# Attention and a gated feed-forward network on eight cores: one line of 512 steps for all engines, weight loads issued by GpSimd

## The chip, the cores and the metric

One Trainium2 chip. The same program runs on 8 cores; each core has two of the 16 sequences and no core waits for another. The metric is device microseconds of the slowest core.

## The reference

Shapes: x is 16 x 2048 x 1024 float32. Cut to what is computed:

```python
xn = layernorm(x)
# attention, 16 heads of 64
K, Q, V = split(xn @ W_kqv.T, 3)
Q, K = rope(Q), rope(K)
scores = Q @ K.T / 8, causal;  probs = softmax(scores)
att = (probs @ V) @ W_o.T
# feed-forward ("ffn") with a token shift
x_prev = xn shifted by one token
xr = mu_r * xn + (1 - mu_r) * x_prev;  xk = mu_k * xn + (1 - mu_k) * x_prev
r = sigmoid(xr @ W_r.T);  k = square(relu(xk @ W_k.T))
out = x + att + r * (k @ W_v.T)
```

## The kernel before

The 2 x 2048 tokens of a core are cut into 8 blocks of 512 tokens (`NBLK = 8`). J = b % 4 is the place of block b in its sequence. Causal attention reaches 512(J+1) keys, so the four kinds of block, J0 to J3, do very different amounts of attention and the same amount of everything else. Activations lie with features on partitions.

For each block TensorE (`tensor`) runs two phases.

- **The dense phase**: `wo(b-1)`, the output projection of the block before (64 matmuls); `kqv(b)`, the K and Q projections (128 matmuls of 512 columns, line 444) and V (128 of 256 columns, line 456). VectorE multiplies each K and Q tile with the sine and cosine maps into `kcall`, `krot`, `qcall`, `qrot`, which share the tile `pt` with the transposed probabilities (`rope`, lines 611 to 616). GpSimd swaps and adds halves by accumulating DMAs (line 310). SyncE moves the results by DMA into `ktil` (line 246) and, twice over, into `qdup` (line 253).
- **The stage** (`stage(b)`): 64 steps and a few more. A step is one unit, 128 queries of one head. TensorE makes its scores (line 467; the causal mask is added by lines 471 and 472), VectorE takes the row maximum (`row_max`; J3 in two parts, lines 658 and 663), ScalarE the exponential (`soft`, lines 735, 739, 741) into `pbuf`. A DMA transpose issued by SyncE (line 266) brings the result into `pt`, and some steps later (`pv_start`, `LAG`) TensorE multiplies it with V (`pv`, line 513). The reciprocal row sums go VectorE, GpSimd (`rb`, line 347), DMA transpose (line 274), and VectorE multiplies them in (line 687). The 24 tiles of the ffn (r, k and v projections, line 490) lie spread over the stage, two steps each. The layer norm of block b+1 stands at its end (`ln_sum`, `ln_sq`, lines 405 and 412; VectorE lines 582 and 592 on whole 128x4096 tiles).

`stage(b)` on TensorE begins with waits for all K and Q moves, all of V and the mix, and `kqv(b)` waits for the layer norm of b. So the two phases alternate on every engine.

Order is fixed by hand in each engine's program. Weights are read in 28 groups of 512 KB for each block (`NGRP`), through `NSLOT = 5` buffers `wbuf`. At the start GpSimd casts each group from float32 to bfloat16 into the DRAM tensor `wtmp` (line 302). All 224 loads from `wtmp` (line 231) are issued by SyncE, in one in-order queue with the transposes and the moves. A load waits for the matmuls that used its slot before.

Of the kernel before, what the change touches and what calls it, by code (L numbers as in the profile page):

```python
# [15 lines left out]
C = 1024  # L16
# [7 lines left out]
NSLOT = 5  # L24
NGRP = 28

WORDER = list(range(12)) + list(range(16, 28)) + list(range(12, 16))
# [4 lines left out]
SQSTEP = (70, 66, 62, 61)  # L32
SUMSTEP = 57

UN = (8, 8, 4, 4)
# [32 lines left out]
def pv_start(b, s):  # L70
    J = b % NJ
    return (s + 1) * UN[J] - 1 + LAG[J]


def rec_step(b, s):
    return (s + 1) * UN[b % NJ] + 1


def nsteps(b):
    return pv_start(b, nsets(b) - 1) + DUR[b % NJ] + 1  # L80


def f_start(n):

    return 1 + n * 55 // 24


def f_end(n):
    return f_start(n) + 1


def f_bank(b, n):
    return (4, 5, 7)[n % 3] if b % NJ < 2 else 7


def f_ring(b):
    return 3 if b % NJ < 2 else 1


def ln_bank(b, which):  # L100

    return f_bank(max(b - 1, 0), 24 + which)


def build_program():
    nc = bass.Bass("TRN2", target_bir_lowering=False)
# [25 lines left out]
    f2 = sbuf("f2", [128, CH * 512], BF16)  # L132
    f3 = sbuf("f3", [128, CH * 512], BF16)
    attn = sbuf("attn", [128, CH * 512], BF16)
# [3 lines left out]
    tmp = [sbuf(f"tmp{i}", [128, 512], F32) for i in range(2)]  # L138
# [20 lines left out]
    for i, v in enumerate(CONST_VALS):  # L159
# [9 lines left out]
    f23 = f2[:].rearrange("p (c t) -> p c t", c=CH)  # L169
    f33 = f3[:].rearrange("p (c t) -> p c t", c=CH)  # L170
    f3w = f3[:].bitcast(F32)
    mean, msq, var, rstd = (f3w[:, 512 * i:512 * i + 512] for i in range(4))
    attn3 = attn[:].rearrange("p (c t) -> p c t", c=CH)

    kcall, krot, qcall, qrot = (pt[:][:, 4096 * i:4096 * i + 4096].rearrange("p (c t) -> p c t", c=CH)
                                for i in range(4))
    cmap, smap = mapblk[:][:, 0:512], mapblk[:][:, 512:1024]

    def p_slot(b, u):
        J = b % NJ  # L180
        return pbuf[:][:, 512 * (J + 1) * (u % NP[J]):512 * (J + 1) * (u % NP[J] + 1)]

    def pt_set(b, s):

        J = b % NJ
        nk, qh = 4 * J + 4, 64 * UN[J]
        sz = 2 * nk * qh
        i = s % NPT[J]
        return pt[:][:, sz * i:sz * i + sz].rearrange("p (j k q) -> p j k q", j=2, k=nk)


    d_cast = [sem(f"d_cast{i}") for i in range(NGRP)]
# [13 lines left out]

    def w_val(i):

        return 16 * (i // NSLOT + 1)

    def p_val(U):
        return 16 * (U // 6 + 1)


    def sync(e):
        def load(i):
            b, g = i // NGRP, i % NGRP
            if b == 0:
                e.wait_ge(d_cast[g], 16)
            if i >= NSLOT:  # L220
                pb, pg = (i - NSLOT) // NGRP, (i - NSLOT) % NGRP
                if pg < 8:
                    e.wait_ge(p_kq, 16 * pb + 2 * pg + 2)
                elif pg < 12:
                    e.wait_ge(p_v, 16 * pb + 4 * (pg - 8) + 4)
                elif pg < 24:
                    e.wait_ge(p_f, 24 * pb + 2 * (pg - 12) + 2)
                else:
                    e.wait_ge(p_wo, 8 * pb + 2 * (pg - 24) + 2)
                e.wait_ge(d_w[i % NSLOT], w_val(i - NSLOT))  # L230
            e.dma_start(out=wbuf[i % NSLOT][:], in_=wtmp_h[WORDER[g]]).then_inc(d_w[i % NSLOT], 16)

        def maps(b):
            if b > 0:
                e.wait_ge(v_kq, 16 * b)
# [6 lines left out]
        def k_moves(b):  # L242
            J = b % NJ
            e.wait_ge(d_kr, 128 * (b + 1))
            for par in range(2):
                e.dma_start(out=kt4[64 * (J % 2):64 * (J % 2) + 64, par::2, J // 2, :],
                            in_=krot[64 * par:64 * par + 64, :, :]).then_inc(d_km, 16)

        def q_moves(b):
            e.wait_ge(d_qr, 128 * (b + 1))  # L250
            for half in range(2):
                for par in range(2):
                    e.dma_start(out=qd3[64 * half:64 * half + 64, par::2, :],
                                in_=qrot[64 * par:64 * par + 64, :, :]).then_inc(d_qm, 16)

        def stage(b):
            J = b % NJ
            for st in range(nsteps(b)):
                if st < 64:
                    h, t, tl, j = unit(b, st)  # L260
                    s = st // UN[J]
                    kext = 512 * J + 128 * (t + 1)
                    e.wait_ge(a_exp, parts_before(b) + parts(b) * (st + 1))
                    if s >= NPT[J]:
                        e.wait_ge(p_pv, 2 * (sets_before(b) + s - NPT[J] + 1))
                    e.dma_start_transpose(out=pt_set(b, s)[:, j, 0:kext // 128, 128 * tl:128 * tl + 128],  # L266
                                          in_=p_slot(b, st)[:, 0:kext]).then_inc(d_p[(64 * b + st) % 6], 16)
                for s in range(nsets(b)):
                    if rec_step(b, s) + 1 == st:
                        S = sets_before(b) + s  # L270
                        e.wait_ge(g_rb, S + 1)
                        if S >= 2:
                            e.wait_ge(v_ev, S - 1)
                        e.dma_start_transpose(out=rr[S % 2][:][:, 0:64 * UN[J]].rearrange("p (t q) -> p t q", q=128),  # L274
                                              in_=rb[S % 2][:][:, 0:64 * UN[J]]).then_inc(d_r[S % 2], 16)
                for g in range(17, 29):
                    if f_end(2 * (g - 17) + 1) + 1 == st and NGRP * b + g < NGRP * NBLK:
                        load(NGRP * b + g)
                if st == 4 and b + 1 < NBLK:
                    maps(b + 1)  # L280

        maps(0)
        load(0)
        for b in range(NBLK):
            for g in range(1, 12):
                load(NGRP * b + g)
            k_moves(b)
            for g in range(12, 16):
                load(NGRP * b + g)
            q_moves(b)  # L290
            load(NGRP * b + 16)
            stage(b)
        e.wait_ge(d_y, 16 * NBLK)


    def gpsimd(e):
        srcs = [(wkqv_h, g) for g in range(12)] + [(h, g) for h in (wo_h, wr_h, wk_h, wv_h) for g in range(4)]

        def cast(g):
            h, col = srcs[WORDER[g]]  # L300
            src = h.rearrange("(c p) f -> p c f", p=128)[:, :, 256 * col:256 * col + 256]
            e.dma_start(out=wtmp_h[WORDER[g]].rearrange("p (c f) -> p c f", c=CH), in_=src).then_inc(d_cast[g], 16)

        def rope(b, first, call, rot, d_sem):

            for hf in range(2):
                e.wait_ge(v_kq, 16 * b + first + 4 * hf + 4)
                for blk in range(4):
                    o, i = 32 * blk, 32 * (blk ^ 1)
                    e.dma_start(out=rot[o:o + 32, 4 * hf:4 * hf + 4, :], in_=call[i:i + 32, 4 * hf:4 * hf + 4, :],  # L310
                                accum_op=OP.add).then_inc(d_sem, 16)

        def x_load(b):
            if b > 0:
                e.wait_ge(p_v, 16 * b)
                e.wait_ge(v_mix, b)
                e.wait_ge(d_x, 16 * b)
# [3 lines left out]
        def x_sq(b):  # L321
            e.wait_ge(d_x, 16 * (b + 1))
            if b > 0:
                e.wait_ge(p_f, 24 * b)
            for c in range(CH):
                e.tensor_tensor(out=f13[:, c, :], in0=xn3[:, c, 1:513], in1=xn3[:, c, 1:513], op=OP.mult
                                ).then_inc(g_sq, 1)
# [39 lines left out]
        for g in range(8):  # L367
            cast(g)
# [485 lines left out]
```

## Time and profile before

| | us |
|---|---|
| median of 3 runs | 2164.11 (2157.98 to 2186.76) |
| the profiled execution | 2175.36 |
| its span on the slowest core (core 5) | 2173.8 |
| spans of the 8 cores | 2144.8 to 2173.8 |

The span runs from the first to the last instruction of core 5. "Busy" counts computing instructions alone; PEld is TensorE's weight load, which overlaps its matmuls. The DMA share is the time that packets took on the core's 16 DMA engines, over 16 times the stretch; packets that overlap on an engine can bring it above 1. The granted clock is that of TensorE as a part of its full speed.

### The profile page before, as it was taken

The page shows a single profiled execution, that of the slowest core. Times are in us where ns is not written, and L with a number is a line of the kernel's source. Part 1 is how long each engine was busy: PE and PEld are TensorE (multiplying, and loading weights), DVE is VectorE, ACT ScalarE, POOL GpSimd, SP SyncE. Part 2 cuts the span into 40 slices and gives each one's busy share as a digit, 9 for nine tenths or more (in the row PEclk, how much of TensorE's full clock was granted, in tenths as well). Part 3 has the DMA queues.
Part 4 walks back from the last instruction along what each step waited for, and adds up shares of the span by engine and source line. Part 5 has one row for each costly group of instructions (what it writes and reads, how often), then busy time and mean ns, then how long its engine had stood idle before and what let it go on. Part 6 is the DMA issues. An engine that isn't in the chain of part 4 may idle for free.

```text
span 2173.8 us, 28713 instructions; the slowest of 8 cores (2144.8 to 2173.8 us)
## 1 busy us (share of the span) xinstructions
PE 1444.9 (66%) x8576; PEld 653.5 (30%) x8576; DVE 1175.5 (54%) x1632; ACT 812.6 (37%) x1568; POOL 371.1 (17%) x485
## 2 busy tenths in 40 slices
PE   4527685767577685677648777577857768566655
PEld 1312233223333233222224223322333323322222
DVE  4403463575466663666556245456746676456653
ACT  0014303641266403665421331265126640356542
POOL 4303311220111210010202130122111121001000
PEclk8768787998899786777769887899879989778777
DMA  9999968998999968888859656999789996789774
GB/s 133 194 168 167 156 179 176 181 175 159 203 181 191 172 175 178 169 151 158 145 99 247 129 118 179 197 182 181 182 193 177 192 172 175 170 149 175 139 140 105
DMA packets 716277, 364.76 MB, mean 168 GB/s; under 512 B 616784, under 2 KB 678240, under 8 KB 715104
## 3 DMA queue, kind: packets, MB, share of 16 engines
q1 hardware_dynamic: 669056, 297.89, 66.6%
q0 software_dynamic: 47072, 65.03, 19.2%
q8 instruction: 75, 1.23, 0.3%
q14 instruction: 74, 0.61, 0.1%
HBM read 184.56 MB, written 31.46 MB: 99 GB/s over the span
## 4 chain that ended last, share of the span: by engine, by line
DMA 28%; PE 27%; SPq 19%; issue 10%; DVE 8%; ACT 6%; POOL 1%; another core or an unknown queue 1%; DVEq 0%; ACTq 0%; POOLq 0%
DMA pt<-pbuf 13%; SPq L266 12%; PE ps L490 7%; DMA qdup<-pt 6%; PE ps L444 5%; PE ps L429 5%; PE ps L513 5%; DMA pt<-pt 4%; SPq L274 4%; PE ps L467 3%; DVE nm L653 2%; DMA wtmp<-wkqvt 2%; ACT pbuf L735 2%; DMA wtmp<-wrt 2%; DVE pt L614 2%
## 5 line engine op out<-in xcount | busy, mean ns | idle before, releaser
L653 DVE TENSOR_REDUCE nm<-ps 128x1 f32<-128x128 f32 (+11 forms) x384 | 389.0, 1020 | 474.9 <-PE ps L472 387.1
L467 PE MATMUL ps<-ktil,qdup 64*128 64x512 bf16 (+3 forms) x1280 | 286.7, 398 | 427.3 <-DMA qdup<-pt 181.8
L735 ACT ACTIVATE pbuf<-ps,nm 128x128 bf16<-128x128 f32 (+11 forms) x384 | 364.9, 953 | 458.7 <-DVE nm L653 333.0
L490 PE MATMUL ps<-f,wbuf 128*128 128x512 bf16 x1536 | 472.9, 425 | 47.7 <-POOL f L339 23.3
L513 PE MATMUL ps<-pt,vtok 128*64 128x256 bf16 (+2 forms) x2048 | 202.5, 340 | 186.2 <-DMA pt<-pbuf 161.0
L467 PEld LDWEIGHTS ps<-ktil,qdup 64*128 64x128 bf16 x1280 | 72.7, 96 | 719.5 <-issue 718.8
L444 PE MATMUL ps<-xn,wbuf 128*128 128x512 bf16 x1024 | 232.1, 388 | 24.7 <-DMA wbuf<-wtmp 12.5
L739 ACT ACTIVATE pbuf<-ps,nm 128x1024 bf16<-128x1024 f32 x128 | 142.5, 1113 | 244.0 <-DVE ps L663 243.4
L775 ACT ACTIVATE vtok<-ps 128x256 bf16<-128x256 f32 x128 | 49.1, 383 | 472.4 <-PE ps L456 472.4
L663 DVE TENSOR_SCALAR_CACHE_REDUCE ps<-ps,nm 128x640 f32<-128x640 f32 (+3 forms) x128 | 139.9, 1093 | 140.1 <-PE ps L467 80.0
L513 PEld LDWEIGHTS ps<-pt,vtok 128*64 128x64 bf16 x2048 | 126.0, 130 | 228.7 <-issue 216.1
L658 DVE TENSOR_REDUCE nm<-ps 128x1 f32<-128x1024 f32 x128 | 156.2, 1220 | 58.0 <-PE ps L467 57.4
L490 PEld LDWEIGHTS ps<-f,wbuf 128*128 128x128 bf16 x1536 | 117.0, 101 | 213.5 <-issue 125.3
L347 POOL CAST rb<-rec 128x256 bf16<-128x256 f32 (+1 forms) x96 | 51.6, 537 | 609.5 <-DVE rec L678 609.2
L444 PEld LDWEIGHTS ps<-xn,wbuf 128*128 128x128 bf16 x1024 | 101.2, 99 | 154.3 <-issue 36.0
L310 POOL DMA_DIRECT2D pt<-pt x128 | 100.9, 1199 | 184.3 <-DVE pt L612 104.1
L456 PE MATMUL ps<-wbuf,xn 128*128 128x256 bf16 x1024 | 116.4, 277 | 10.4 <-DMA wbuf<-wtmp 10.4
L429 PE MATMUL ps<-attn,wbuf 128*128 128x512 bf16 x512 | 120.9, 399 | 2.6 <-DVE attn L687 2.6
L741 ACT ACTIVATE pbuf<-ps,nm 128x640 bf16<-128x640 f32 (+3 forms) x128 | 121.0, 945 | 0.0
L471 PE MATMUL ps<-mtile,sel 64*128 64x128 bf16 x512 | 120.6, 236 | 0.0
L336 POOL TENSOR_SCALAR f<-tmp 128x512 bf16<-128x512 f32 x64 | 39.4, 616 | 455.3 <-ACT tmp L749 451.3
L456 PEld LDWEIGHTS ps<-wbuf,xn 128*128 128x128 bf16 x1024 | 101.7, 99 | 25.7 <-issue 11.2
(60 smaller groups left out, 1310.9 us busy)
## 6 DMA issues: line engine op xcount, KB each, us to landing
wbuf<-wtmp SPq DMA_DIRECT2D x224, 512.0 KB, 5.4
pt<-pt POOLq DMA_DIRECT2D x128, 128.0 KB, 7.3
qdup<-pt SPq DMA_DIRECT2D x32, 512.0 KB, 12.7
y<-f POOLq DMA_DIRECT2D x8, 2048.0 KB, 7.9
xn<-x POOLq DMA_DIRECT2D x8, 1024.0 KB, 13.2
ktil<-pt SPq DMA_DIRECT2D x16, 512.0 KB, 11.2
pt<-pbuf SPq DMA_TRANSPOSE x512, 4.1
f<-x POOLq DMA_DIRECT2D x16, 512.0 KB, 11.4
```

The lines of the kernel that those rows point to most:

```text
L266: e.dma_start_transpose(out=pt_set(b, s)[:, j, 0:kext // 128, 128 * tl:128 * tl + 128], in_=p_slot(b, st)[:, 0:kext]).then_inc(d_p[(64 * b ...
L429: mm = e.matmul(bank(fco % 4), wb3[i % NSLOT][:, dc, 128 * fc2:128 * fc2 + 128], attn3[:, dc, :], start=(dc == 0), stop=(dc == CH - 1))
L444: mm = e.matmul(bank(n % 4), wb3[i % NSLOT][:, ci, 128 * fc2:128 * fc2 + 128], xn3[:, ci, 1:513], start=(ci == 0), stop=(ci == CH - 1))
L456: mm = e.matmul(bank(m % 4)[:, 0:256], xn3[:, ci, 1 + 128 * tt:129 + 128 * tt], wb3[i % NSLOT][:, ci, :], start=(ci == 0), stop=(ci == CH ...
L467: mm = e.matmul(ps[:, co:co + N], qs, kt4[r:r + 64, h, chn // 2, 0:N], start=True, stop=not D)
L490: mm = e.matmul(bank(f_bank(b, n)), wb3[i % NSLOT][:, ci, 128 * fc2:128 * fc2 + 128], rhs[:, ci, :], start=(ci == 0), stop=(ci == CH - 1))
L513: mm = e.matmul(ps[64 * j:64 * j + 64, 512 * 6 + qs:512 * 6 + qh], vt3[:, kti, 64 * (h0 + j):64 * (h0 + j) + 64], pt_set(b, s)[:, j, kti, ...
L653: e.tensor_reduce(out=nm[:, u:u + 1], in_=ps[:, co:co + kext], axis=AX.X, op=OP.max, negate=True).then_inc(v_max, 1)
L658: e.tensor_reduce(out=nm0[:, u:u + 1], in_=ps[:, c0:c0 + 1024], axis=AX.X, op=OP.max, negate=True).then_inc(v_max, 1)
L663: e.tensor_scalar(out=ps[:, c1:c1 + k1], in0=ps[:, c1:c1 + k1], scalar1=-1.0, scalar2=nm0[:, u:u + 1], op0=OP.mult, op1=OP.min, accum_out= ...
L735: e.activation(P[:, 0:kext], ps[:, co:co + kext], AF.Exp, bias=nm[:, u:u + 1], scale=1.0, accum_out=l0[:, u:u + 1]).then_inc(a_exp, 1)
L739: e.activation(P[:, 0:1024], ps[:, c0:c0 + 1024], AF.Exp, bias=nm[:, u:u + 1], scale=1.0, accum_out=l0[:, u:u + 1]).then_inc(a_exp, 1)
```

## The change

The alternation of phases goes. All five engines walk one line of steps, `for g in range(FIRST, LAST)` with `FIRST, LAST = -21, 64 * NBLK + 14`; step g = 64b + u has unit u of block b. A list `FILL` places each dense tile ("filler", 8 matmuls of 512 columns or 16 of 256) in a step of its own: 58 fillers in the 64 steps of a block (50 in block 0, 44 in block 7), 14 ahead of step 0 and 8 behind step 511.

```diff
+NSLOT = 4
+def fillers():
+    order = [("K", 4, 8), ("V", 4, 8), ("r", 0, 2), ("O", 0, 4), ("Q", 4, 8), ("O", 4, 8), ("r", 2, 6), ("s", 0, 1),
+             ("r", 6, 8), ("k", 0, 4), ("q", 0, 1), ("k", 4, 8), ("K", 0, 4), ("v", 0, 2), ("V", 0, 4), ("v", 2, 4),
+             ("Q", 0, 4), ("v", 4, 8)]
...
+            if kind == "O":
+                fb = b - 1
+            elif kind in "sq" or (kind in "KVQ" and lo == 0):
+                fb = b + 1
...
+                st = j * 16 // 15
```

s and q are the two sums of the layer norm. So steps 0 to 22 of a block hold the second halves of its own K, V and Q and the output projection of the block before; steps 27 to 56 hold the layer norm and the first halves of K, V, Q of the block behind; r, k, v of its own lie between.

```diff
     def tensor(e):
+        for g in range(FIRST, LAST):
...
+                if u % 32 == 0:
+                    e.wait_ge(d_km[u // 32], 32 * (b + 1))
+                    e.wait_ge(d_qm[u // 32], 64 * (b + 1))
...
+                score_wait(b, u, 0)
...
+            for S in range(len(SETS)):
+                if PVS[S] <= g < PVS[S] + DUR[SETS[S][0] % NJ]:
+                    pv(S, g - PVS[S])
+            if g in AT:
+                filler(AT[g], 0)
+            if live and J == 3:
+                score_wait(b, u, 1)
+                scores(b, u, (2, 3), 2 * ((2 * u + 1) % 3))
+            if g in AT:
+                filler(AT[g], 1)
```

Moves and loads go to GpSimd; SyncE keeps the transposes, the maps and the 28 stores of fresh weights:

```diff
     def gpsimd(e):
+        def load_cast(w):
...
+            wait_slot(e, w)
+            e.dma_start(out=wb3[w % NSLOT], in_=src).then_inc(d_wc[w % NSLOT], 16)
+        def load(w):
...
+            wait_slot(e, w)
+            e.wait_ge(d_ws[first % NSLOT], 16 * stores_on(first))
+            e.dma_start(out=wbuf[w % NSLOT][:], in_=wtmp_h[GROUP[w]]).then_inc(d_w[w % NSLOT], 16)
...
+                    if step_of("K", b, 4 * half + 3) + 1 == g:
+                        swap_add(b, "K", half)
+                    if step_of("K", b, 4 * half + 3) + 4 == g:
+                        k_moves(b, half)
+                    if step_of("Q", b, 4 * half + 3) + 1 == g:
+                        swap_add(b, "Q", half)
+                        if half == 1 and b < LASTB:
+                            x_load(b + 1)
+                    if step_of("Q", b, 4 * half + 3) + 4 == g:
+                        q_moves(b, half)
```

A fresh group is cast straight from the float32 weights into its slot, used there, and stored to `wtmp` by SyncE (`keep`) for the later blocks. Of the 224 loads 28 are such. `load_step(w)` puts load w in the step behind the last filler that used its slot, which is 6 steps or more ahead of its own first filler. K and Q moves come in halves of 8 heads (32 and 64 DMAs of half the size, for 16 and 32), and rope works in a buffer of its own, `rt`, of 4 tiles; it also holds the statistics of the layer norm. `f2` is doubled, `attn` has 10 tiles for 8, `tmp` is single, and the scratch for GpSimd's DMA descriptors is set to 8192 bytes a partition. VectorE centers and normalizes tile by tile (8 + 8 instructions of 128x512 for one + one of 128x4096). V tiles leave PSUM in pairs (8 instructions of 512 columns for 16 of 256 a block, ScalarE). The first units of a block no longer wait for the last fillers of the block before; `units_over` and `sets_over` give the waits where the rings of two kinds of block overlap. Scores, maxima, exponentials, transposes and P times V keep their number and size.

## Rows read from the trace of the kernel before

**Rows 1.** The cores: span and granted clock of the slowest.

```profile
core 5: 2173.8 us, clock 0.819
```

**Rows 2.** The page, busy times and the DMA share in 40 slices.

```profile
PE 1444.9 (66%) x8576; PEld 653.5 (30%) x8576; DVE 1175.5 (54%) x1632; ACT 812.6 (37%) x1568; POOL 371.1 (17%) x485
...
DMA  9999968998999968888859656999789996789774
```

**Rows 3.** Windows: length, busy (count) by engine, clock, DMA share, GB/s.

```profile
0.00:154.00 154.00, 58.70 (x272) 29.55 (x272) 45.64 (x71) 8.68 (x19) 41.84 (x54) 0.75 1.09 173
154.00:287.00 133.00, 90.93 (x471) 34.61 (x471) 52.23 (x94) 48.61 (x148) 38.04 (x43) 0.80 0.95 144
...
365.00:512.00 147.00, 98.34 (x592) 36.76 (x592) 85.62 (x92) 77.48 (x148) 27.80 (x34) 0.87 0.97 154
...
1207.00:1326.00 119.00, 88.05 (x463) 33.73 (x461) 49.82 (x92) 48.90 (x148) 27.74 (x34) 0.83 0.58 120
1326.00:1405.00 79.00, 57.88 (x328) 31.82 (x326) 41.44 (x68) 6.13 (x16) 14.10 (x18) 0.87 0.88 213
1405.00:1543.00 138.00, 101.98 (x600) 37.64 (x596) 86.87 (x94) 77.56 (x148) 28.21 (x34) 0.89 0.91 164
1543.00:1618.00 75.00, 54.65 (x317) 30.61 (x316) 38.84 (x65) 6.13 (x16) 14.15 (x18) 0.90 0.91 224
1618.00:1805.00 187.00, 126.33 (x878) 58.27 (x877) 120.29 (x109) 105.57 (x148) 29.18 (x42) 0.85 0.90 166
1805.00:1880.00 75.00, 58.52 (x334) 32.04 (x330) 39.76 (x67) 6.13 (x16) 13.12 (x17) 0.89 0.83 211
1880.00:2149.00 269.00, 166.72 (x1050) 68.41 (x1050) 159.65 (x247) 147.33 (x273) 21.37 (x34) 0.74 0.78 143
2149.00:2174.00 25.00, 13.84 (x64) 6.08 (x62) 5.96 (x9) 0.00 (x0) 0.57 (x1) 0.83 0.21 85
```

**Rows 4.** DMA queues: packets, MB, share; and issues: count, size, us to landing.

```profile
q1 hardware_dynamic: 669056, 297.89, 66.6%
q0 software_dynamic: 47072, 65.03, 19.2%
...
wbuf<-wtmp SPq DMA_DIRECT2D x224, 512.0 KB, 5.4
pt<-pt POOLq DMA_DIRECT2D x128, 128.0 KB, 7.3
...
qdup<-pt SPq DMA_DIRECT2D x32, 512.0 KB, 12.7
...
wtmp<-wkqvt POOLq DMA_DIRECT2D x12, 512.0 KB, 34.4
```

**Rows 5.** Waits in the window 1405 to 1543, then in 1880 to 2149.

```profile
PE ps L467 <- DMA qdup<-pt: 21.1, 1, 21.1
```

```profile
PE ps L513 <- DMA pt<-pbuf: 40.4, 14, 8.7
```

**Rows 6.** Groups of instructions: the parts of a J3 unit, and one projection's matmuls.

```profile
L444 PE MATMUL ps<-xn,wbuf 128*128 128x512 bf16 x1024 | 232.1, 388 | 24.7 <-DMA wbuf<-wtmp 12.5 <-DVE xn L595 12.2
...
L658 DVE TENSOR_REDUCE nm<-ps 128x1 f32<-128x1024 f32 x128 | 156.2, 1220 | 58.0 <-PE ps L467 57.4
L739 ACT ACTIVATE pbuf<-ps,nm 128x1024 bf16<-128x1024 f32 x128 | 142.5, 1113 | 244.0 <-DVE ps L663 243.4 <-issue 0.3
L663 DVE TENSOR_SCALAR_CACHE_REDUCE ps<-ps,nm 128x640 f32<-128x640 f32 (+3 forms) x128 | 139.9, 1093 | 140.1 <-PE ps L467 80.0 <-PE ps L472 57.0 <-DVE nm L658 0.2
```

**Rows 7.** Groups of instructions: what GpSimd spends on issuing a DMA.

```profile
L310 POOL DMA_DIRECT2D pt<-pt x128 | 100.9, 1199 | 184.3 <-DVE pt L612 104.1 <-DVE pt L616 73.7 <-issue 6.5
...
L364 POOL DMA_DIRECT2D y<-f x8 | 4.5, 567 | 173.7 <-DVE f L603 173.7
```

**Rows 8.** The chain that ended last: one dense phase of 72 matmuls.

```profile
1555.30 15.71 PE ps L444 x72
```

More of the change, by code:

```diff
@@ L23 @@
 NBLK = BSEQ * NJ
-NSLOT = 5
+NSLOT = 4
 NGRP = 28
-WORDER = list(range(12)) + list(range(16, 28)) + list(range(12, 16))
+LASTB = NBLK - 1
 NP = (6, 6, 4, 3)
@@ L67, in unit @@
     return 2 * (s // 2) + r % 2, 2 * (s % 2) + r // 2, r // 2, r % 2
-def pv_start(b, s):
-    J = b % NJ
[L72 to L102, printed above, removed]
+SETS = [(b, s) for b in range(NBLK) for s in range(nsets(b))]
@@ new lines, in sets_over, with p_off, units_over @@
+def sets_over(b, s):
+    lo, sz = pt_off(b, s)
+    if s >= NPT[b % NJ]:
+        return sets_before(b) + s - NPT[b % NJ] + 1
+    need = 0
+    for t in range(nsets(b - 1) if b else 0):
+        o, z = pt_off(b - 1, t)
+        if o < lo + sz and lo < o + z:
+            need = sets_before(b - 1) + t + 1
+    return need
+def p_off(b, u):
+    J = b % NJ
+    return 512 * (J + 1) * (u % NP[J]), 512 * (J + 1)
+def units_over(b, u):
+    J = b % NJ
+    if u >= NP[J]:
+        return [64 * b + u - NP[J]]
+    lo, sz = p_off(b, u)
+    out = []
+    if b:
+        for t in range(64 - NP[(b - 1) % NJ], 64):
+            o, z = p_off(b - 1, t)
+            if o < lo + sz and lo < o + z:
+                out.append(64 * (b - 1) + t)
+    return out
@@ new lines, with step_of, by_act, evac_count @@
+FILL = fillers()
+INDEX = {f[1:]: i for i, f in enumerate(FILL)}
+AT = {f[0]: i for i, f in enumerate(FILL)}
+assert len(AT) == len(FILL)
+def step_of(kind, b, n):
+    return FILL[INDEX[kind, b, n]][0]
+def by_act(kind):
+    return kind in "rkV"
+def evac_count(i):
+    a = by_act(FILL[i][1])
+    return sum(1 for f in FILL[:i + 1] if by_act(f[1]) == a)
+def fill_banks():
+    out, k = [], 0
+    for st, kind, b, n in FILL:
+        if st < 0 or (st // 64) % NJ < 2 or st >= 64 * NBLK:
+            out.append((4, 5, 7)[k % 3])
+            k += 1
+        else:
+            out.append(7)
+    return out
@@ new lines, with stream_pos, stream_end, stores_on @@
+BANK = fill_banks()
+WBASE = {"K": 0, "Q": 4, "V": 8, "O": 12, "r": 16, "k": 20, "v": 24}
+STREAM = [i for i, f in enumerate(FILL) if f[1] not in "sq" and f[3] % 2 == 0]
+GROUP = [WBASE[FILL[i][1]] + FILL[i][3] // 2 for i in STREAM]
+FRESH = [g not in GROUP[:w] for w, g in enumerate(GROUP)]
+def stream_pos(kind, b, n):
+    return STREAM.index(INDEX[kind, b, n - n % 2])
+def stream_end(w):
+    st, kind, b, n = FILL[STREAM[w]]
+    return INDEX[kind, b, n + 1]
+def stores_on(w):
+    return sum(1 for v in range(w % NSLOT, w + 1, NSLOT) if FRESH[v])
@@ L212, in p_val, with wait_slot @@
         return 16 * (U // 6 + 1)
-    def sync(e):
[L216 to L231, printed above, removed]
+    def wait_slot(e, w):
+        if w >= NSLOT:
+            e.wait_ge(p_fl, stream_end(w - NSLOT) + 1)
+            wait_weights(e, w - NSLOT)
+            if stores_on(w - NSLOT):
+                e.wait_ge(d_ws[w % NSLOT], 16 * stores_on(w - NSLOT))
@@ L240, in maps, with p_turn @@
                         ).then_inc(d_map, 16)
-        def k_moves(b):
+        def p_turn(b, u):
             J = b % NJ
[L244 to L254, printed above, removed]
@@ L256, in stage @@
-        def stage(b):
-            J = b % NJ
[L258 to L292, printed above, removed]
+            h, t, tl, j = unit(b, u)
+            s, U = u // UN[J], 64 * b + u
+            kext = 512 * J + 128 * (t + 1)
+            e.wait_ge(a_exp, parts_before(b) + parts(b) * (u + 1))
@@ L293, in sync @@
+        for g in range(FIRST, LAST):
+            for w in range(len(STREAM)):
+                if FILL[STREAM[w]][0] == g and FRESH[w]:
+                    keep(w)
+            if g == FIRST:
+                maps(0)
+            if 0 <= g < 64 * LASTB and g % 64 == 22:
+                maps(g // 64 + 1)
+            if 0 <= g < 64 * NBLK:
+                p_turn(g // 64, g % 64)
+            for S in range(len(SETS)):
+                if rec_step(S) + 1 == g:
+                    r_turn(S)
         e.wait_ge(d_y, 16 * NBLK)
@@ L297, in gpsimd @@
         srcs = [(wkqv_h, g) for g in range(12)] + [(h, g) for h in (wo_h, wr_h, wk_h, wv_h) for g in range(4)]
-        def cast(g):
-            h, col = srcs[WORDER[g]]
+        def load_cast(w):
+            h, col = srcs[GROUP[w]]
             src = h.rearrange("(c p) f -> p c f", p=128)[:, :, 256 * col:256 * col + 256]
[L302 to L311, printed above, removed]
+            wait_slot(e, w)
+            e.dma_start(out=wb3[w % NSLOT], in_=src).then_inc(d_wc[w % NSLOT], 16)
@@ new lines, in load, with swap_add @@
+        def load(w):
+            first = GROUP.index(GROUP[w])
+            wait_slot(e, w)
+            e.wait_ge(d_ws[first % NSLOT], 16 * stores_on(first))
+            e.dma_start(out=wbuf[w % NSLOT][:], in_=wtmp_h[GROUP[w]]).then_inc(d_w[w % NSLOT], 16)
+        def swap_add(b, kind, half):
+            e.wait_ge(v_fl, evac(kind, b, 4 * half + 3))
+            for blk in range(4):
+                o, i = 32 * blk, 32 * (blk ^ 1)
+                e.dma_start(out=rot[o:o + 32], in_=call[i:i + 32], accum_op=OP.add).then_inc(d_rope, 16)
@@ new lines, in k_moves, with q_moves @@
+        def k_moves(b, half):
+            J, h0 = b % NJ, 8 * half
+            e.wait_ge(d_rope, 64 * (4 * b + 2 * half + 1))
+            if b and J == 0:
+                e.wait_ge(p_qk, chunks_before(b) - (0 if half else 4 * 32))
+            for par in range(2):
+                e.dma_start(out=kt4[64 * (J % 2):64 * (J % 2) + 64, h0 + par:h0 + 8:2, J // 2, :],
+                            in_=rot[64 * par:64 * par + 64]).then_inc(d_km[half], 16)
+        def q_moves(b, half):
+            h0 = 8 * half
+            e.wait_ge(d_rope, 64 * (4 * b + 2 * half + 2))
+            if b:
+                e.wait_ge(p_qk, chunks_before(b) - (0 if half else (b - 1) % NJ * 32 + 32))
+            for dup in range(2):
+                for par in range(2):
+                    e.dma_start(out=qd3[64 * dup:64 * dup + 64, h0 + par:h0 + 8:2, :],
+                                in_=rot[64 * par:64 * par + 64]).then_inc(d_qm[half], 16)
@@ new lines, in gate, with residual @@
+        def gate(kind, b, n):
+            e.wait_ge(a_fl, evac(kind, b, n))
+            if kind == "r":
+                e.wait_ge(v_mixk, 8 * b + n + 1)
+                e.tensor_scalar(out=f33[:, n, :], in0=tmp[:], scalar1=0.5, scalar2=0.5,
+                                op0=OP.mult, op1=OP.add).then_inc(g_f, 1)
+            else:
+                e.tensor_tensor(out=f13[:, n, :], in0=f13[:, n, :], in1=f13[:, n, :], op=OP.mult).then_inc(g_f, 1)
+        def residual(b):
+            e.wait_ge(v_fl, evac("v", b, 7))
+            for half in range(2):
+                e.dma_start(out=f2[b % 2][:][:, 2048 * half:2048 * half + 2048],
+                            in_=x_h[b // NJ, b % NJ][:, 2048 * half:2048 * half + 2048],
+                            accum_op=OP.add).then_inc(d_res, 16)
@@ L712, in vector @@
-        ln_1(0)
-        ln_2(0)
-        for b in range(NBLK):
-            if b > 0:
-                wo(b - 1)
-            kqv(b)
-            stage(b)
-        wo(NBLK - 1)
+        for g in range(FIRST, LAST):
+            if 0 <= g < 64 * NBLK:
+                row_max(g // 64, g % 64)
+            for S in range(len(SETS)):
+                if PVS[S] + DUR[SETS[S][0] % NJ] == g:
+                    attn_out(S)
+            for b in range(NBLK):
+                for c in range(CH):
+                    if cent_step(b, c) == g:
+                        center(b, c)
+                    if mul_step(b, c) == g:
+                        normalize(b, c)
+            if g in AT and not by_act(FILL[AT[g]][1]):
+                take(AT[g])
+            for S in range(len(SETS)):
+                if rec_step(S) == g:
+                    recip(S)
+            for b in range(NBLK):
+                for n in range(CH):
+                    if 64 * b - 6 + n // 2 == g:
+                        diff(b, n)
+                for n in range(CH):
+                    if 64 * b - 3 + n // 2 == g:
+                        mix_r(b, n)
+                    if 64 * b + 1 + n == g:
+                        mix_k(b, n)
```

672 lines of the change are left out of this document (343 added, 329 removed).

## The prediction

> **What bounds the kernel now.** I read the cores first: core 5 sets the time, 2173.8 us at a clock of 0.819 [rows 1]. Then the page [rows 2]: TensorE is busy for 66%, VectorE 54%, ScalarE 37%, GpSimd 17%. No computing engine is near its limit, but the line of DMA slices is mostly eights and nines, and the two queues add up to 86% of 16 engines [rows 4]. That average hides two kinds of stretch, so the windows by phase decide [rows 3]. A dense phase takes 75 to 79 us: TensorE works through it, then waits. In block 5 the first scores wait 21.1 us for the Q moves [rows 5]. The stage takes 119 us in J0, 138 in J1, 187 in J2, 269 in J3 (blocks 4 to 7). The DMA engines are nearly full in J1 and J2 (0.91, 0.90), less so in J3 (0.78) and little in J0 (0.58). So two things cost time: seven alternations, with some 20 us of idle TensorE each, and DMA work, which is full in half of the stages already.
>
> **The sum.** The change leaves the bytes of transposes, weights and activations as they are; it spreads the dense work over the steps. So I add, for each kind of block, what each resource is busy in stage and dense phase, and let the largest stand for the time. All from rows 3:
>
> DMA, share times length. Dense phases: 0.88 x 79, 0.91 x 75, 0.83 x 75 = 70, 68, 62; I take 68. Stages: 0.58 x 119 = 69; 0.91 x 138 = 126; 0.90 x 187 = 168; 0.78 x 269 = 210. A block then needs 137 (J0), 194 (J1), 236 (J2), 278 us (J3).
>
> TensorE: 57 + 88 = 145; 57 + 102 = 159; 57 + 126 = 183; 57 + 167 = 224. VectorE, 39 and the stage: 89, 126, 160, 199. GpSimd stays low (below).
>
> J1 and J2 are then DMA-bound: 194 and 236. They were 138 + 79 = 217 and 187 + 75 = 262. In J0 TensorE's 145 us leads; at 64 steps that is 2.3 us each. The Q moves of the first half are issued in step 60 of the block before and the scores of step 0 wait for them: 4 x 2.3 = 9 us of cover against a landing of 12.7 [rows 4], so some 4 us are left over and J0 takes 150. J3 has a chain of its own: part 2 of the maximum (1.09), part 1 of the exponential (1.11), scores, and the accumulator reads and hand-overs, with the first maximum of 1.22 on VectorE beside them [rows 6]; the stage shows the pace, 269 / 67 = 4.0 us a step, of which 40.4 us in all are TensorE's waits for transposes [rows 5]. A full filler is 8 matmuls of 15.71 / 72 = 0.22 us [rows 8], 1.75 us, where a step had half of one. I take 285 us, a little over the DMA's 278, for it was 269 + 75.
>
> 150 + 194 + 236 + 285 = 865, twice 1730.
>
> The start: now 154 us pass before the first scores, at a DMA share of 1.09 [rows 3], because 17 of 28 casts stand ahead of them. The other 11 lie in stage 0: 0.95 x 133 = 126 us of DMA against the 69 of block 4, so a cast costs (126 - 69) / 11 = 5.2 us of all DMA engines. The change needs 6 groups ahead of step 0 and prefetches 4 more. The first cast lands late (34.4 us in the median [rows 4]); behind it come the layer norm, K, V, Q, the rope adds and the moves (7.3 and 12.7). I take 100 us to step 0. The 18 casts left are 94 us of DMA in block 0, where J0 has 13 spare: + 80.
>
> The end: P times V of the last set, 64 output matmuls (14 us) and the store; now 25 us behind the stage [rows 3], I take 30. Block 7 has no next block to prepare: about half a dense phase of DMA (30 us) less, so the chain of J3 alone rules: - 20.
>
> **GpSimd and SyncE.** GpSimd gains 196 loads from `wtmp` and 96 moves. Loads by SyncE don't show what GpSimd takes for one. Its nearest rows: 567 ns for y, also 128 long rows, and 1199 ns for a rope add of 128 short ones [rows 7]. I take 0.7 for a load, 1.2 for a move: 137 + 115 = 252 us, on a GpSimd that is busy 371: 623, a third of the span, so nothing in throughput; at the upper end 350. Below nothing is possible too: SyncE loses its loads, so a transpose no longer queues behind one that waits for a slot. What is not free is the order. Behind a waiting GpSimd instruction stand the weight loads, the squares for the ffn, and `widen`, for which SyncE's transpose of the reciprocals waits, and behind that the next transposes of P, and behind these ScalarE. `k_moves` and `q_moves` wait for rope adds issued 3 steps before: 7 us in J0 against 7.3 to land plus four issues. The loads themselves have 6 steps of cover, 14 us in J0, against 5.4 from SyncE or 12.7 as slow as a move. I take 2 or 3 us of stall for each of 4 moves in J0 and J1: + 20, in a range of 0 to 80. If that cover is gone, a rival below begins.
>
> VectorE's split layer norm (16 instructions for 2) and the V pairs on ScalarE lie beside DMA-bound steps: nothing, and up to 5 us a block, if VectorE led. The doubled buffers remove waits for y and the residual that now cost little.
>
> Here a rule of the Trainium skill speaks against the change. The rows show that issuing costs GpSimd 0.57 us in quiet and 1.20 us in the mean beside VectorE's rope multiplies [rows 7]. The page "SBUF — State Buffer" (section "SBUF: two separate sides") says that VectorE in a mode that takes the port pair it shares with GpSimd locks GpSimd out of writing DMA descriptors, and that the remedy is to issue from SyncE or ScalarE. The 0.6 us between those rows would fit it; by it all 292 new issues would cost 0.6 us more, 175 us of GpSimd, still beside other work.
>
> Sum: 1730 + 100 + 80 + 30 - 20 + 20 = 1940 us of span. The profiled execution is 1.6 us longer than its span; its 2175.4 stands 0.5% above the median of the runs, 2164.1. Scaled to the median: (1940 + 1.6) x 0.995 = 1932, I say **1935**.
>
> **Rivals.**
>
> A. The DMA share is stretched by queueing and isn't demand. For: the same J1 stage shows 0.97 x 147 = 143 us in block 1 and 126 in block 5; the shares pass 1. Against: GB/s are nearly the same (154, 164) where the share is full, and a full share goes with late transposes. Then TensorE and the J3 chain rule: 150, 165, 200, 262, twice 777 = 1554, with 100 + 50 + 30 + 20: **1755**.
>
> B. The engines hold each other in the single line. ScalarE takes a tile before the next exponential, VectorE before the next maximum, TensorE stands at each filler's bank and at both halves of the moves. For: in J3, chain and filler add up rather than overlap. Against: rings of 2 to 4 units give slack in the other blocks. Priced at 0.3 us on each of the 448 steps behind block 0, 134 us: **2070**. About a third of this case lies within 2% of before.
>
> C. Slower: weights arrive late. A slot is freed, GpSimd gets to the load, it lands behind rope adds, x and moves in the same in-order queue, and is used. With 4 slots (5 before) and 28 loads a block, a block lasts at least 7 turns of a slot. At a turn of 22 us nothing changes in J1 (7 x 22 = 154). For: 4 slots for 5; casts land in 34.4 us; GpSimd's queue also waits for rope adds. Against: loads land in 5.4 us, moves in 12.7, and two fillers use a slot for 5 us. It decides from 7 turns = 229 us, a turn of 33 us: J0 and J1 then cost 2 x (79 + 35) = 228 us more, and the gain is gone. At a turn of 36, blocks of 252: 2 x (102 + 58 + 16) = 352 more, **2290**.
>
> D. It doesn't do what it says: boundaries still drain. Each block's step 0 waits for moves issued four steps before. If each of 7 still costs the 21 us of [rows 5]: + 147, about 2080; I count it with B.
>
> **How the numbers follow.** The forecast 1935 has 0.50: the DMA share is full over whole stages, and that can't be packed away. A has 0.20, B with D 0.18, C 0.12. The range is 1770 to 2150: below it lies about half of A, above it a fifth of B and most of C, together 2 in 10; it also holds the 0 to 80 us of GpSimd's stalls. Faster by over 2% (what a measurement of this kernel can tell, here below 2121): 0.50 + 0.20 + 0.13 = 0.83. Within 2% 0.07 (B's rest and the low edge of C). Slower 0.10.
>
> **What would show it.** Right: no window of 10 us or more without scores behind step 0; DMA share of 0.9 and more throughout J1 and J2; blocks of 150, 194, 236, 285 us; first scores near 100 us; block 0 near 230; TensorE's total wait for weights under 50 us; GpSimd busy near 620. Wrong: DMA share under 0.8 with blocks of J1 near 165 (A); J1 to J3 long while the DMA share is low and the waits of maximum, exponential and scores lead (B); TensorE waiting for `wbuf` and equal block lengths from J0 to J2 (C); a wait for `qdup` of over 10 us at each block start (D).

## The result, and the profile after

The changed kernel takes 2302.93 us in the median (2272.61 to 2318.35, 4 runs) against 2161.05; the ratio is 1.058, 95% interval [1.0493, 1.0668]. It is slower; I had forecast 1935 and faster. Some executions, whatever the kernel, are slower, most of them with half of the cores at a lower clock; the ratios and all times below leave such executions out, which puts the changed kernel at 2286 us (three runs) for its 2302.93.

The page after, busy times, DMA slices and queues:

```profile
span 2291.5 us, 31107 instructions; the slowest of 8 cores (2202.4 to 2291.5 us)
...
PE 1439.7 (63%) x8576; PEld 638.8 (28%) x8576; DVE 1220.8 (53%) x1744; ACT 798.2 (35%) x1504; POOL 548.1 (24%) x777
...
DMA  8899999899997999987899979979999799988885
...
q1 hardware_dynamic: 615488, 169.95, 52.0%
q0 software_dynamic: 82976, 192.98, 44.2%
```

Against [rows 2, 4]: the bytes are the same, 365 MB, and the DMA share is now full from end to end. But 52.0 + 44.2 = 96.2% of 2291 is 2204 us of all DMA engines, where 85.8% of 2174 was 1865. The same bytes took 339 us more. TensorE is busy for 63% of the span, where it was 66%.

The packets themselves took longer. Both traces have 589,824 packets of 256 bytes, at least five in six of them from the transposes of P; their mean goes from 24.2 to 30.0 ns, which over 16 engines is some 210 of the 339 us.

Windows by block, from one block's first transpose to that of the next (columns as in [rows 3]):

```profile
0.00:91.00 91.00, 32.70 (x149) 15.69 (x150) 32.37 (x59) 5.12 (x8) 31.85 (x42) 0.75 0.84 145
...
292.00:567.00 275.00, 167.81 (x934) 70.52 (x933) 138.75 (x183) 83.21 (x159) 69.84 (x94) 0.82 1.10 156
567.00:862.00 295.00, 183.03 (x1190) 86.92 (x1189) 164.74 (x187) 109.63 (x158) 65.95 (x98) 0.84 1.00 161
862.00:1224.00 362.00, 225.35 (x1401) 96.46 (x1399) 211.63 (x332) 151.75 (x283) 67.36 (x100) 0.79 0.90 156
1224.00:1398.00 174.00, 137.24 (x773) 62.17 (x770) 95.71 (x168) 54.26 (x156) 66.30 (x92) 0.89 0.95 174
```

Block 1 (J1) takes 275 us, block 2 (J2) 295, block 3 (J3) 362, block 4 (J0) 174. In [rows 3] block 5, also J1, took 138 + 79 = 217 with its dense phase. The share is 0.90 to 1.10, and only 156 to 174 GB/s move, where the dense phases moved 211 to 224.

Where it went shows first in the waits for transposes and moves (total, times, longest), and then in the transposes themselves (SyncE, duration of the issue in ns and us to landing, min/median/max):

```profile
ACT pbuf L883 <- DMA pt<-pbuf: 189.7, 27, 33.2
...
PE ps L626 <- DMA qdup<-rt: 109.0, 7, 21.5
...
ACT pbuf L887 <- DMA pt<-pbuf: 81.7, 6, 34.1
```

```profile
L394 SPq DMA_TRANSPOSE pt<-pbuf x512: 1095/1513/32822, 91.3 to 2256.8; - x171
...
DMA to landing us min/median/max: 2.2/5.2/42.7
```

The same view of the kernel before, with the waits of ScalarE for its transposes:

```profile
L266 SPq DMA_TRANSPOSE pt<-pbuf x512: 1083/1398/10882, 155.9 to 2140.9; - x171
...
  ACT pbuf L735: 124.1, 52
...
DMA to landing us min/median/max: 2.2/4.1/21.3
```

The median issue is hardly longer, the median landing by 1.1 us. The slowest transpose took 43 us for 21, and SyncE was held at one issue for 33 us. ScalarE stands for want of a free `pbuf` for 190 + 82 us, where it stood for 124.

One such hold, at the end of block 2: three windows, then SyncE, GpSimd and ScalarE in order of time:

```profile
800.00:825.00 25.00, 18.44 (x133) 8.62 (x132) 18.84 (x25) 11.08 (x16) 5.24 (x8) 0.99 1.11 169
825.00:860.00 35.00, 9.08 (x45) 3.48 (x42) 14.71 (x20) 3.60 (x5) 5.24 (x8) 0.60 1.17 115
860.00:870.00 10.00, 7.62 (x32) 2.49 (x34) 6.04 (x11) 4.48 (x9) 1.26 (x2) 0.55 0.94 168
```

```profile
821.69 25.50 SPq L394 DMA_TRANSPOSE pt<-pbuf  x4
847.34 10.03 SPq L403 DMA_TRANSPOSE rr<-rb  x1
...
825.12 2.51 POOL L460 DMA_DIRECT2D qdup<-rt  x4 [9.05 <-DMA rt<-rt]
827.60 0.57 POOL L435 DMA_DIRECT2D wbuf<-wtmp  x1
...
828.49 1.86 POOL L500 DMA_DIRECT2D f<-x  x2
...
859.67 1.11 ACT L887 ACTIVATE pbuf<-ps,nm 128x1024 bf16<-128x1024 f32 x1 [24.15 <-DMA pt<-pbuf]
```

GpSimd issues four Q moves, a weight load and the two halves of the residual in some 5 us; all go into GpSimd's queue, and none waits for a transpose. The DMA share rises to 1.17 while the rate falls to 115 GB/s, four transposes of P hold SyncE for 25.50 us, one of the reciprocals for another 10.03, and ScalarE waits 24.15 us. TensorE is busy for 9 of 35 us and its granted clock is 0.60 in the mean of the stretch. Such a place is at the end of most blocks, and another near steps 18 to 26, where x is loaded and y stored.

### The profile page after: what moved, and what is told of

Its sections match the earlier page's. It is cut to its first block, busy times and chain, and to the rows that moved or that the text cites. A ratio compares the mean times of both kernels' runs of the same rounds, so it can differ in the third digit from the quotient of the medians.

```text
span 2291.5 us, 31107 instructions; the slowest of 8 cores (2202.4 to 2291.5 us)
## 1 busy us (share of the span) xinstructions
PE 1439.7 (63%) x8576; PEld 638.8 (28%) x8576; DVE 1220.8 (53%) x1744; ACT 798.2 (35%) x1504; POOL 548.1 (24%) x777
## 3 DMA queue, kind: packets, MB, share of 16 engines
q0 software_dynamic: 82976, 192.98, 44.2%
## 4 chain that ended last, share of the span: by engine, by line
DMA 27%; PE 26%; SPq 20%; issue 9%; DVE 9%; ACT 5%; POOL 3%; DVEq 0%; POOLq 0%; ACTq 0%
SPq L394 17%; PE ps L614 17%; DMA pt<-pbuf 17%; DMA rr<-rb 4%; PE ps L626 3%; PE ps L670 3%; DMA rt<-rt 2%; PE ps L602 2%; DMA wtmp<-wbuf 2%; DVE nm L803 2%; SPq L403 2%; POOL f L475 1%; ACT pbuf L887 1%; DVE xn L721 1%; ACT pbuf L889 1%
## 5 line engine op out<-in xcount | busy, mean ns | idle before, releaser
L614 PE MATMUL ps<-f,wbuf 128*128 128x512 bf16 x1536 | 416.7, 414 | 79.8 <-ACT tmp L906 45.7
L614 PE MATMUL ps<-xn,wbuf 128*128 128x512 bf16 x1024 | 291.1, 430 | 73.8 <-DVE rt L759 24.5
L670 PE MATMUL ps<-pt,vtok 128*64 128x256 bf16 (+2 forms) x2048 | 184.9, 314 | 197.6 <-DMA pt<-pbuf 189.8
L435 POOL DMA_DIRECT2D wbuf<-wtmp x196 | 117.5, 600 | 518.4 <-PE ps L614 428.4
L614 PEld LDWEIGHTS ps<-f,wbuf 128*128 128x128 bf16 x1536 | 139.4, 103 | 273.2 <-issue 153.1
L670 PEld LDWEIGHTS ps<-pt,vtok 128*64 128x64 bf16 x2048 | 109.8, 120 | 233.4 <-issue 221.1
L614 PE MATMUL ps<-attn,wbuf 128*128 128x512 bf16 x512 | 140.3, 420 | 51.1 <-DVE f L764 38.7
L840 DVE TENSOR_TENSOR attn<-ps,rr 128x256 bf16<-128x256 f32 (+1 forms) x96 | 48.8, 508 | 198.0 <-DMA rr<-rb 191.2
L906 ACT ACTIVATE tmp<-ps 128x512 f32<-128x512 f32 x64 | 38.2, 597 | 241.7 <-POOL f L492 148.2
L442 POOL DMA_DIRECT2D rt<-rt x128 | 102.9, 1216 | 15.0 <-DVE rt L754 8.9
## 6 DMA issues: line engine op xcount, KB each, us to landing
xn<-x POOLq DMA_DIRECT2D x8, 1024.0 KB, 17.6
```

Source lines behind the costliest of these rows:

```text
L614: mm = e.matmul(out, wb[:, ci, 128 * fc2:128 * fc2 + 128], rhs, start=(ci == 0), stop=(ci == CH - 1))
L670: mm = e.matmul(ps[64 * j:64 * j + 64, 512 * 6 + qs:512 * 6 + qh], vt3[:, kti, 64 * (h0 + j):64 * (h0 + j) + 64], pt_set(b, s)[:, j, kti, ...
```

## The experiments

Times are medians; ratios are to the kernel before on the same chip. Differences from the changed kernel are from 2286. They are differences of times; taken from the ratios, which allow for the chip, they come out up to 17 us otherwise. Where a number of gaps is given, it counts the gaps of over 8 us between the starts of two transposes of P in the trace: 39 in the changed kernel, 521 us in all.

**Which traffic holds the transposes.** The first two take one kind of it away, beside two that look at the weights.

```diff
 # e1_no_residual; the same for the source
-e.dma_start(out=f2[b % 2][:][:, 2048 * half:2048 * half + 2048],
+e.dma_start(out=f2[b % 2][:][:, 2048 * half:2048 * half + 16],
```

> Leaves out all but 16 of 2048 columns of each residual accumulate from x (the output lacks x there); its waits stay. Theory H (holding): in the changed kernel a float32 transfer by GpSimd beside the transposes holds them for 20 to 40 us, and the residual in step 61 is one of two such places in each block. Then the gaps of over 8 us between transposes at steps 60 to 63 go (now 14 to 34 us in blocks 1 to 6) and 100 to 170 us of 2300 go: 2130 to 2200. Theory K (coupling of the engines, my rival B): the residual is a bystander, the gap comes from the Q moves and the block boundary: the time stays at 2280 to 2310.

2223.26 us, ratio 1.030 [1.0195, 1.0405]: 63 us less, short of the 100 to 170 that H wanted. Of the gaps at steps 61 to 63, which six blocks had, one block still has one, as H had it; 37 gaps are left, 406 us.

```diff
 # e2_no_x_y
+n = 512 if b == 0 else 16
-e.dma_start(out=xn3[:, :, 1:513], ...
+e.dma_start(out=xn3[:, :, 1:1 + n], ...
+n = 4096 if b == LASTB else 16
-e.dma_start(out=y_h[b // NJ, b % NJ], in_=f2[b % 2][:]) ...
+e.dma_start(out=y_h[b // NJ, b % NJ][:, 0:n], in_=f2[b % 2][:][:, 0:n]) ...
```

> Leaves out all but 16 of 512 columns of every x tile from block 1 on and all but 16 columns of every stored row of y up to block 6; waits stay. Theory H: the second place is steps 18 to 26, where x is loaded and y is stored; the gaps of 10 to 22 us there go and 100 to 150 us are saved: 2150 to 2200. Theory K: those gaps belong to the Q moves of the second half and to the layer norm, and stay: 2280 to 2310.

2237.64 us, ratio 1.0367 [1.0288, 1.0445]: 48 us less, half of the least that H wanted, and 38 gaps are left, 450 us. So x, y and residual are real costs, and not the main one.

```diff
 # e3_sync_loads: load(w) moves from gpsimd(e) to sync(e)
+for w in range(NSLOT, len(STREAM)):
+    if load_step(w) == g and not FRESH[w]:
+        load(w)
```

> The same line of steps; the 196 loads from wtmp are issued by SyncE, in the same steps, in one queue with the transposes; the 28 casts stay on GpSimd. Theory H says that the float32 transfers hold the transposes whoever issues the weights: within 3% of 2300. Rival W (the weight loads in GpSimd's queue share the DMA engines with the transposes, packet by packet, and that is what costs): 2130 to 2200, and the landing of a transpose goes from 5.2 us back to about 4.1.

2113.98 us, ratio 0.9809 [0.9751, 0.9868]. The same loads in the same steps, issued by SyncE, give back 172 us. H falls as the main cause. W named the right place, but the time is 16 us under its range. The single line is then 1.9% faster than the kernel before, just under the 2% that I take for clear. The blocks in its windows:

```profile
289.00:514.00 225.00, 154.33 (x906) 66.84 (x906) 132.04 (x177) 82.12 (x155) 57.22 (x69) 0.86 1.12 185
514.00:781.00 267.00, 179.39 (x1191) 85.66 (x1192) 160.34 (x188) 110.81 (x160) 53.29 (x72) 0.87 1.03 179
781.00:1128.00 347.00, 214.23 (x1389) 93.80 (x1389) 208.26 (x333) 151.53 (x282) 52.36 (x72) 0.83 0.96 164
1128.00:1311.00 183.00, 143.82 (x807) 64.98 (x803) 96.37 (x175) 54.57 (x157) 53.18 (x64) 0.88 0.87 170
```

Block 1 goes from 275 to 225, block 2 from 295 to 267, block 3 from 362 to 347; block 4 from 174 to 183. The share stays about full, and the rate in block 1 is 185 for 156 GB/s. The median landing of a transpose, 4.8 us, did not come back to 4.1 as W had it, and the mean of the 256-byte packets is 28.1 ns, between 24.2 and 30.0. 27 gaps are left, 362 us.

```diff
 # e4_no_reloads
-e.dma_start(out=wbuf[w % NSLOT][:], in_=wtmp_h[GROUP[w]])
+e.dma_start(out=wbuf[w % NSLOT][:][:, 0:16], in_=wtmp_h[GROUP[w]][:, 0:16])
```

> Leaves out all but 16 of 2048 columns of the 196 reloads of weights (so the products from block 1 on are of old weights); all waits and steps stay. It takes away 100 MB of 365. Theory H: the median step gets shorter a little, the long holds shrink but stay, 2050 to 2150. Rival W: the holds go too and the time falls under 1900. Theory K (engines hold each other): hardly anything, over 2200.

2061.08 us, in one run, so without an interval. That is in H's range of 2050 to 2150, and W's "under 1900" is missed by far: the long holds stay, as H had it (one transpose took 38.2 us to land; 27 gaps, 334 us). Without the 100 MB of reloads the kernel gains 225 us, and 172 of these also come back by putting the loads in SyncE's queue. There they cost some 50 us, as far as one run tells.

**What the line costs by itself.**

```diff
 # e5_small_transposes
-e.dma_start_transpose(out=pt_set(b, s)[:, j, 0:kext // 128, 128 * tl:128 * tl + 128],
-                      in_=p_slot(b, u)[:, 0:kext])
+e.dma_start_transpose(out=pt_set(b, s)[:, j, 0:1, 128 * tl:128 * tl + 128],
+                      in_=p_slot(b, u)[:, 0:128])
```

> The changed kernel, but each of the 512 transposes moves only the first 128 of its 128 to 2048 columns (so P times V works on zeros and leftovers); a memset of the tile they write is added at the start. Weights, x, y, moves and all waits stay. Theory K (the engines hold each other in the single line, whatever the DMA does): 2150 to 2300. Theory T (the line runs at the pace of the transposes, and everything else that moves costs by slowing them): under 1900, with TensorE's 1440 us of matmuls and the J3 chain as the next bound, 1750 to 1850.

1922.97 us, ratio 0.8853 [0.8765, 0.8942]: outside both ranges, nearer to T. The bytes of the transposes cost 363 us here. 19 gaps are left, 214 us, so not every gap in the changed kernel is a transpose held by traffic. Two lines of its page:

```profile
PE 1384.0 (72%) x8576; PEld 624.0 (32%) x8576; DVE 1238.3 (64%) x1745; ACT 796.9 (41%) x1504; POOL 549.9 (29%) x777
...
DMA  6889898937573454551447957694747256443113
```

The DMA engines are about half busy behind block 0, and it still takes 1923.

```diff
 # e11_small_sync: e5 with load(w) in sync(e), as in e3
```

> The changed kernel with transposes of 128 columns (as in the run of small transposes, 1923) and the reloads by SyncE. If the issuer matters only through the transposes' bytes, it makes no difference here: 1900 to 1940. If GpSimd's own order or issue time costs 190 us by itself, it falls to about 1750 to 1850.

1895.85 us, ratio 0.8760 [0.8699, 0.882], 4 us under the range. With small transposes the issuer makes 27 us, and the intervals overlap; with full ones it makes 172. So it is not GpSimd's order and issue time that cost the most, but the meeting of the loads with the bytes of the transposes.

```diff
 # e12_little_traffic: e1, e2, e4 and e5 together
```

> The changed kernel with almost no DMA traffic behind block 0: transposes of 128 columns, reloads of 16 of 2048 columns, residual of 16 columns, x (from block 1) of 16 columns a tile and y (up to block 6) of 16 columns a row; moves, rope adds, casts of block 0 and every wait stay. If the 1923 of small transposes is still a matter of traffic, it falls by 100 us or more, under 1820. If it is the pace of the engines in the single line, it stays between 1850 and 1920; that would mean that my sum, which gave TensorE alone 145 to 224 us a block, left out what the hand-overs cost.

1809.38 us, ratio 0.8313 [0.8203, 0.8423]. Another 114 us go, just past the bound I had set for traffic. TensorE and the DMA slices:

```profile
PE 1344.3 (74%) x8441; PEld 619.3 (34%) x8576; DVE 1237.6 (69%) x1745; ACT 797.5 (44%) x1504; POOL 553.4 (31%) x777
...
DMA  7879787802423123030213523242324022220001
```

Behind block 0 the DMA engines are mostly idle, and no engine is above 74%: some 1810 us is what the engines' own work, their hand-overs, the block boundaries, the start with its casts and the end need together. No run takes these apart. The runs stack up: 1809, + 114 for reloads, x, y and residual, + 363 for the transposes' bytes beside them = 2286. With SyncE's loads the last term is 2114 - 1896 = 218.

**A queue of its own, or GpSimd.**

```diff
 # e7_scalar_loads: load(w) moves to scalar(e), behind soft() of the step
```

> The 196 reloads are issued by ScalarE instead of GpSimd, in the same steps: a queue of their own, but one fed by hardware. If what costs 190 us is that the weights no longer stand in one queue with the transposes, it stays at 2250 to 2310. If it is GpSimd's way of issuing or GpSimd's order, it falls to the 2114 of the loads by SyncE, at most 2150.

2261.66 us, ratio 1.0432 [1.0346, 1.0519]. It stays on the side of GpSimd: 24 us of the 172 come back, not clear of the noise, and 148 don't. Its transposes:

```profile
L394 SPq DMA_TRANSPOSE pt<-pbuf x512: 1095/1555/25592, 92.9 to 2214.2; - x171
...
DMA to landing us min/median/max: 2.2/5.1/49.3
```

The slowest landing is as late as with GpSimd, and the mean 256-byte packet takes 30.8 ns. What matters in the main is that the loads are no longer in line with the transposes. ScalarE's loads also stand ahead of its next exponential, so part of the 148 may be its own: its trace shows 40 + 6 us of waits for the stores of fresh weights, which its loads need, and none that is put down to a slot.

```diff
 # e9_old_gpsimd_loads: before.py, reloads of blocks 1 to 7 in gpsimd(e), with semaphores d_wp
+for g in range(1, 5):                  # ahead of y_store(b - 1)
+    load(NGRP * b + g)
+load(NGRP * b + k)                     # two ahead of each half of rope()
+load(NGRP * b + k + 1)
+for g in range(13, 17):                # ahead of x_load(b + 1)
+    load(NGRP * b + g)
...
+for g in range(17, 29):                # in the stage, in the steps where SyncE had them
+    if f_end(2 * (g - 17) + 1) + 1 == st and NGRP <= NGRP * b + g < NGRP * NBLK:
+        load(NGRP * b + g)
```

> The kernel before, in its two phases, with only the issuer changed: the 196 reloads of blocks 1 to 7 are issued by GpSimd, in the places of its program that answer to SyncE's. 12 of 28 loads a block lie beside transposes there, where the changed kernel has all 28. If a load in a queue of its own costs by slowing transposes (190 us for 196 loads, about 1 us each), 84 loads cost 80 us: 2220 to 2260. If the cost came from GpSimd's order in the single line alone, it stays at 2150 to 2190.

2191.35 us, ratio 1.0145 [1.0096, 1.0193]: in the old kernel the issuer alone costs some 30 us. That is more than nothing and under the 54 to 94 that I had expected; it is at the upper edge of the other theory, 2150 to 2190. So this run decides for neither. A price per load doesn't carry over from one schedule to the other. That the old kernel has holes in which to catch up is my reading, not shown.

**Toward a better version.**

```diff
 # e8_spread (GpSimd's loads) and e6_sync_loads_spread (SyncE's)
+for n in range(CH):
+    if step_of("v", b, 7) + 1 + n == g:
+        residual(b, n)                 # 512 columns each; was 2 x 2048 at once
+    if b < LASTB and step_of("Q", b, 7) + 1 + n == g:
+        x_load(b + 1, n)
+    if step_of("O", b, n) + 1 == g:
+        y_store(b, n)
```

> The changed kernel with reloads by GpSimd, and x, residual and y cut into 8 pieces, one a step. Burst: 2303 less 100 to 150, so 2150 to 2200. Bytes: 2270 to 2310.

> Reloads by SyncE (2114), and x, the residual and y cut into 8 pieces of 512 columns each, one a step. If it is the burst that holds the transposes, the gaps over 8 us shrink and 50 to 120 us go: 2000 to 2060. If it is the bytes, the same time is lost in more steps: 2090 to 2130.

e8: 2262.32 us, ratio 1.0402 [1.0302, 1.0501]; e6: 2082.04 us, ratio 0.9583 [0.9515, 0.9651]. They gain 24 and 32 us (39 and 49 by the ratios). The interval of e8 touches that of the changed kernel, that of e6 is clear of e3; both lie between the expectations of burst and of bytes. In e8 the longest issue of a transpose falls from 32.8 to 17.6 us and the time follows by no more than that, so the tail alone is not what costs. 28 gaps, 301 us, are left in e6.

```diff
 # e10_sync_moves: e6, with k_moves and q_moves in sync(e) behind p_turn() of the step
```

> Reloads by SyncE and x, residual, y in pieces (2082), and now the 96 moves of K and Q by SyncE too, so that only what must cast or accumulate is left to GpSimd. One queue for the plain transfers is cheaper by the same rule: 12.6 + 12.6 MB of moves against 100 MB of reloads would give 190 x 25 / 100 = 50 us, so 2020 to 2060. Rival: SyncE now waits for the rope adds with the transposes behind it, 4 times a block, and the time rises to 2090 to 2150.

2059.14 us, ratio 0.9518 [0.949, 0.9546], 4.8% faster than the kernel before; of 2020 to 2060 it reaches the upper end. Over e6 it gains 23 us (14 by the ratios), and the two intervals overlap a little: that SyncE's waits for the rope adds cost less than the moves did in the other queue is likely, not shown. Its transposes:

```profile
L419 SPq DMA_TRANSPOSE pt<-pbuf x512: 1095/1562/10855, 93.7 to 2024.6; - x171
...
DMA to landing us min/median/max: 2.2/5.1/19.2
```

The tail is back to that of the kernel before: 19.2 us at most to land for 42.7, 10.9 us at most in issue for 32.8, while the medians are those of the changed kernel. The pieces did most of it; e6 already has 25.7 and 17.9. The mean 256-byte packet takes 25.9 ns.

## Why the prediction was wrong

- **The alternation goes**: right in the main. Scores follow through all 512 steps, the first transpose comes at 91 us (100 forecast), block 0 takes 201 us (230). But my sign "no window of 10 us or more without scores" did not come: TensorE waits for `qdup` seven times, 15.6 us in the mean.
- **The sum over DMA shares** is the first step that failed, as I put it: "all from rows 3: DMA, share times length". I read a share as a demand that adds up. It is the time that packets take, and the same bytes took 339 us more in other company. The sign I had named for being right, a share of 0.9 and more in J1 and J2, came true (1.10, 1.00) with blocks of 275 and 295 us for 194 and 236. A full share did not tell my case from a worse one; the rate in GB/s would have. With SyncE's loads the same blocks still take 225 and 267. J3, which I had put down to its own chain, took 362 and 311 us for 285 and 265.
- **"GpSimd and SyncE ... + 20, in a range of 0 to 80"** is the second: moving the reloads out of the transposes' queue costs 172 us (e3). I had looked for the cost in GpSimd's time and order. There it wasn't: a load took GpSimd 0.60 us (0.7 estimated), a move 0.64 or 0.65 (1.2), and it is busy 548 us for 623. I even booked a gain, "a transpose no longer queues behind one that waits for a slot". Queueing with them was the cheaper way. Of the 351 us between forecast and measurement these 172 go with the queue of the reloads, and 179 are still there with SyncE's loads.
- The rule of the Trainium skill that I weighed ("SBUF — State Buffer", section "SBUF: two separate sides"), that VectorE can keep GpSimd from writing descriptors: 0.60 us in the mean and 1.74 at most over 196 loads leave no room for 0.6 us more on each. It did not decide here. Another one bears on the case: "DMA: Bandwidth & Descriptors", section "Issuing engines are not separate DMA queues", says that DMAs of all issuers run on the same 16 engines and interleave, and that several issuers save only issue time. The runs agree as to the shared engines (52.0% and 44.2% of the same 16). They do not agree that issue time is all: a load took 0.36 us of SyncE in the median of e3, and taking it off SyncE cost 172 us in sum.
- **Rivals.** A's premise, that the share isn't demand, was right, and its 1755 is near the 1809 of the line without traffic; but the transfers, which it left out, are 477 us of the time. For B the 1809 is no support: it is only 54 us over A's sum, which has nothing for hand-overs outside J3's chain; and the granted clock was higher there (0.906 for 0.818). C had the right place, the queue, and the wrong victim: TensorE waits 11 us in all for reloads, the transposes wait instead. D's sign came: a wait for `qdup` of over 10 us in the mean of seven, 109 us in all for the 147 that I had priced. The kernel before had 182 us in eight, and 52 us in five are left even without traffic.
- The forecast 1935 is close to the 1923 of small transposes. That is no support for its working: there the DMA engines are half idle, and the engines' own pace gives what I had put down to DMA.

Open: what inside the DMA engines makes packets slow when two queues meet. The traces show that the transposes' packets get longer with the loads in another queue, and no run looked below that. Which of the 179 us comes from the dense work's transfers in general, and which from the moves and casts still in GpSimd's queue, is not separated either. Nor did any run try fewer hand-overs, which the 1809 would ask for.

## What to carry to other kernels

A DMA share near 1 says that packets are in flight, not that bytes flow: compare GB/s between stretches before adding shares up. If DMA transposes are on the critical path, try the plain transfers in the transposes' own queue, in order, and leave to GpSimd only those that cast or accumulate, in small pieces; in this kernel that was the fastest version that moves all the bytes. Work packed out of a quiet phase into a busy one takes its transfers along; price these where they land, not where they came from.

## What was not expected of the hardware

100 MB of weight loads cost some 50 us in the transposes' queue (2114 against 2061 without them, the latter in one run) and 225 in GpSimd's. One transpose of the reciprocals, 128 x 256 values, held SyncE's issue for 10.03 us while the DMA share was 1.17 and the rate 115 GB/s. And in that stretch the granted clock was 0.60, against 0.99 in the 25 us before, with TensorE busy for 9 of 35 us. In the 10 us behind it the clock was 0.55, near the lower of its two levels (1.2 and 2.4 GHz). The matmuls of line 614 (128x512) before the hold and behind it, length, busy time and count:

```profile
800.00:825.00 25.00, 11.39 (x48) 4.25 (x48) 0.99 1.11 169
...
860.00:870.00 10.00, 5.40 (x12) 1.30 (x12) 0.55 0.94 168
```

One took 0.24 us before and 0.45 behind. So a hold is paid once more in slower matmuls.
